# One transpose for both parts of q, the keys' diagonal tile by four scaled copies, the router's logits inside the attention, and a reordered slot loop

## The chip, the cores and the metric

The kernel runs as one program on one core of a Trainium2 chip. The time is device microseconds of that core from its first to its last instruction; lower is better. The core's engines are TensorE (PE in the rows; PEld is its weight load), VectorE (DVE), ScalarE (ACT), GpSimd (POOL) and SyncE (SP, which only issues DMAs). They run their own instruction streams in order and meet only at semaphores. The times of before come from three runs, and one further run was profiled.

## The reference

The input is `x` of 16 sequences, 128 tokens, 256 columns, in float32. Six blocks follow one another, each `x = layernorm(x + block(x))`:

```
L0_attn   q,k,v = x@w_attn + b;  causal softmax(q k^T / 4) v;  @w_proj + b      (16 heads of 16)
L0_xattn  per token a gated sum over 8 expert pairs of matrices
L0_ffn    attention without mask, scores * 2 sigmoid(q . scale_w); out * sigmoid(out@gate_w + gate_b) @ out_w
          x = ln(src + attn); logits = x @ moe_gate_w + moe_gate_b; top 2 of 8
          chosen = max index of the two; one expert's FFN (256 -> 512, layernorm, gelu, -> 256), times w1+w2; ln
L1_attn   attention with rotary embedding (band covers all 128 tokens)
L1_xattn  attention, keys and values from ctx_512
L1_ffn    6 of 8 gated experts and a shared one
```

## The kernel before, in words

**Stages.** `CAUSAL` attention (16 sequences, from 11 to 228 us), the first experts (to 590), `SCALED` attention (to 833), `routing` (to 893), `slots` (to 1060), `ROTARY` and `CROSS` attention in one pipeline of 32 sequences (to 1450), and the last experts (to 1678). A stage begins when all engines have left the one before it.

**Attention.** `attention` (line 326) runs a software pipeline. In one step `p` is the newest sequence (projected to q, k, v), `a` the one before it (scores and softmax), `c` the one before that (probabilities times values), and `l` the oldest (output projection and layernorm). `attention_steps` (line 78) calls `step` on every engine with these four, and the order inside each engine's `step` is written by hand. Every step of the steady part does the same work.

**Precision.** Each of q and k is split in a high part (rounded to float32r) and a low part (the rest). The 16 heads lie in four groups `g` of four heads. `kparts` holds, for each head, 16 columns of high part and 16 of low part, so that 4 heads give 128 rows when TensorE transposes them into bank `QKB`. `qhigh` and `qlow` hold the high and the low part of q, each written twice per head (128x512), and are transposed to banks `VB` and `OTB`; ScalarE scales both into `qhT` and `qlT` (lines 569, 571). `kdiag` is the keys' block-diagonal tile: ScalarE copies the 32 rows of heads 0 and 1 of each group, VectorE those of heads 2 and 3 (`keep_kT`, line 416); all else in it was set to zero once by a memset (line 741). `scores(a, g)` multiplies `qhT` and `qlT` with `kdiag` (lines 527, 528) and fills one of two banks.

**Order on TensorE in a step of before** (lines 430 to 507): transposes of `kparts`, of `qhigh`, of `att` of `l` (waits for VectorE's `att`, line 700), of `qlow`; transposes of probabilities 0 and 1 of `c`; output product of `l`; transposes of `x` of `p`; `scores` 0 and 1 of `a`; values 0 of `c`, probabilities 2; q and k of `p` (line 482); values 1, probabilities 3; `scores` 2; v of `p` (line 497); values 2 and 3; `scores` 3; transposes of the output `oT` of `c`.

**Around it.** VectorE takes the row maximum of each score bank (`row_max`, line 712), copies transposed probabilities out (`keep_probs`, line 708), makes q and k from `QKB` (lines 642 to 670), the low part of k (line 680), the denominators and `att` (lines 695, 700), and the layernorm. ScalarE does the exponentials (line 554). GpSimd makes `qlow` (line 754) and, for `SCALED`, the affine part of the layernorm into `xo` (lines 762, 765). SP stores `xo` to `xr_dram`.

**Routing.** `routing` (line 1043) loads the rows from `xr_dram`, and in four groups transposes them, copies them out and multiplies them with `wlog` on TensorE (lines 1065 to 1072, 1156 to 1165). VectorE then adds the bias and runs a chain of small instructions from line 1098 to line 1142, each waiting for the one before. GpSimd copies `x2` into `rows` at the start of the stage (line 1172), and after line 1138 scatters the rows with 16 indirect DMAs.

**Slots.** `slots` (line 1186) takes 23 tiles of 128 routed rows through one expert each, again as a pipeline of four (`x`, `a`, `c`, `d` from new to old). For `a` VectorE makes the statistics of the hidden layer (lines 1379 to 1381), for `c` the residual `res` and its statistics (lines 1402 to 1405), for `d` the two last normalisations (lines 1369 to 1374, and `z`, line 1391). Each statistic becomes a reciprocal root on GpSimd: `rs1` for `a`, `rs2` for `c`, `rs3` for `d`. GpSimd also makes `w1`, `xw` and `xpb` for `c` (lines 1249 to 1254) and scatters `z`.

## Time and profile before

| what | us |
|---|---|
| median of three runs (1672.72 to 1676.49) | 1676.02 |
| the profiled execution: its own time | 1680.01 |
| the profiled execution: its span | 1678.2 |
| TensorE busy | 1488.6 (89% of the span) |
| VectorE busy | 1198.6 (71%) |
| ScalarE busy | 789.1 (47%) |
| GpSimd busy | 423.7 (25%) |

The span runs from the first to the last instruction, and the time of the execution is 1.8 us longer. A busy TensorE isn't TensorE at its peak, as its matmuls are pipelined and their ends are modelled. Most of the argument rests on single steps of the pipelines, so the rows below are mostly lines of the timeline: start, duration, engine, line, operation, output<-inputs, count, and in brackets how long the engine had been idle and what ended that.

### The profile page before, as it was taken

How to read it: one execution, taken by the hardware profiler on the slowest of the kernel's cores; microseconds unless marked ns; L12 is line 12 of the kernel's file. 1: busy time of each engine (PE TensorE's matmuls, PEld its weight loads, DVE VectorE, ACT ScalarE, POOL GpSimd, SP SyncE). 2: the span in 40 equal slices, each digit the busy share in tenths (PEclk: the TensorE clock that was granted, in tenths of full speed). 3: DMA queues.
4: the chain of work that ended last, by engine and by line, in shares of the span. 5: the costliest groups of instructions: out<-in, count | busy, mean ns of one | idle time of the engine just before them, and what ended most of it. 6: DMA issues, size and time to landing. Idle time of an engine off the chain costs nothing. (4 is left out here: it accounts for less than half of the span.)

```text
span 1678.2 us, 29974 instructions
## 1 busy us (share of the span) xinstructions
PE 1488.6 (89%) x9738; PEld 1121.7 (67%) x9761; DVE 1198.6 (71%) x2550; ACT 789.1 (47%) x2075; POOL 423.7 (25%) x523
## 2 busy tenths in 40 slices
PE   6999989999999969999545888599999999769997
PEld 4666679988998946666443544366667777558886
DVE  4888864555455668888423777599999999677777
ACT  4677731222112147777312343476677777423332
POOL 2222131112020022222324777121222222340000
PEclk9999989999999989999757999799999999879999
DMA  5330010000000040000112211200001000000000
GB/s 174 125 115 15 1 52 26 25 12 25 12 25 13 0 201 11 11 11 11 50 71 84 62 59 42 110 20 20 20 30 30 21 20 11 1 1 1 13 14 26
DMA packets 37252, 65.81 MB, mean 39 GB/s; under 512 B 8068, under 2 KB 26501, under 8 KB 36364
## 3 DMA queue, kind: packets, MB, share of 16 engines
q1 hardware_dynamic: 33164, 51.82, 9.4%
q0 software_dynamic: 3968, 12.48, 2.0%
q8 instruction: 64, 1.05, 0.3%
q14 instruction: 56, 0.46, 0.1%
HBM read 45.54 MB, written 19.66 MB: 39 GB/s over the span
## 5 line engine op out<-in xcount | busy, mean ns | idle before, releaser
L554 ACT ACTIVATE probs<-bank,negmax 128x128 f32<-128x128 f32 x1024 | 289.1, 386 | 75.6 <-DVE negmax L712 75.6
L754 POOL TENSOR_TENSOR qlow<-qk,qhigh 128x512 fp32r<-128x512 f32 x64 | 82.2, 1284 | 539.9 <-ACT qhigh L598 539.9
L944 ACT ACTIVATE hid_high<-bank 128x512 fp32r<-128x512 f32 x128 | 76.7, 599 | 273.7 <-PE bank L899 273.7
L974 DVE SCALAR_TENSOR_TENSOR hid_low<-bank,hid_high 128x512 fp32r<-128x512 f32 x128 | 87.6, 689 | 140.1 <-ACT hid_high L944 137.6
L712 DVE TENSOR_REDUCE negmax<-bank 128x4 f32<-128x512 f32 x256 | 171.0, 683 | 12.7 <-PE bank L528 12.6
L708 DVE COPY probsT<-bank 128x512 f32<-128x512 f32 x256 | 169.6, 684 | 14.0 <-PE bank L427 12.2
L427 PE MATMUL bank<-ident,probs 128*128 128x128 f32 x1024 | 150.3, 280 | 0.0
L913 PE MATMUL bank<-wb_high,hid_high 128*128 128x256 f32 x512 | 144.3, 282 | 0.0
L915 PE MATMUL bank<-wb_high,hid_low 128*128 128x256 f32 x512 | 144.2, 282 | 0.0
L914 PE MATMUL bank<-wb_low,hid_high 128*128 128x256 f32 x512 | 144.1, 281 | 0.0
L527 PE MATMUL bank<-kdiag,qhT 128*128 128x512 f32 x256 | 129.7, 507 | 1.5 <-ACT probs L554 1.2
L427 PEld LDWEIGHTS bank<-ident,probs 128*128 128x128 f32 x1024 | 111.5, 141 | 25.4 <-issue 23.8
L543 PEld LDWEIGHTS bank<-probsT,v 128*32 128x32 f32 x2048 | 43.1, 108 | 89.6 <-issue 57.4
L543 PE MATMUL bank<-probsT,v 128*32 128x128 f32 x2048 | 99.1, 283 | 2.8 <-DVE probsT L708 0.8
L897 PE MATMUL bank<-xT_high,wa_high 128*128 128x512 f32 x256 | 101.2, 395 | 0.0
L528 PE MATMUL bank<-kdiag,qlT 128*128 128x512 f32 x256 | 101.0, 395 | 0.0
L898 PE MATMUL bank<-xT_low,wa_high 128*128 128x512 f32 x256 | 101.0, 395 | 0.0
L899 PE MATMUL bank<-xT_high,wa_low 128*128 128x512 f32 x256 | 101.0, 394 | 0.0
L482 PE MATMUL bank<-wqkv,xT 128*128 128x512 f32 x192 | 95.8, 623 | 4.3 <-ACT xT L578 4.3
L914 PEld LDWEIGHTS bank<-wb_low,hid_high 128*128 128x128 f32 x512 | 96.5, 188 | 1.3
L913 PEld LDWEIGHTS bank<-wb_high,hid_high 128*128 128x128 f32 x512 | 96.4, 188 | 1.3
L915 PEld LDWEIGHTS bank<-wb_high,hid_low 128*128 128x128 f32 x512 | 96.4, 188 | 0.0
(272 smaller groups left out, 3452.7 us busy)
## 6 DMA issues: line engine op xcount, KB each, us to landing
routed_dram<-fill POOLq DMA_DIRECT2D x1, 5934.0 KB, 21.0
t_row<-routed_dram SPq DMA_DIRECT2D x23, 258.0 KB
w_raw<-in_wa SPq DMA_DIRECT2D x8, 512.0 KB, 3.2
w_raw<-in_wb SPq DMA_DIRECT2D x8, 512.0 KB, 3.2
wa<-in_wa SPq DMA_DIRECT2D x1, 4096.0 KB, 12.1
wb<-in_wb SPq DMA_DIRECT2D x1, 4096.0 KB, 22.2
x<-x_dram SPq DMA_DIRECT2D x32, 128.0 KB, 2.1
wqkv<-in_wqkv SPq DMA_DIRECT2D x1, 2304.0 KB, 8.4
```

The costliest lines, as they stand in the source:

```text
L427: ins = pe.transpose(dst[:, k * P:(k + 1) * P], src_of(k), ident[:])
L527: pe.matmul(s[:], qhT[:, g, :], kdiag[:, g], start=a.stage != CAUSAL, stop=False)
L528: pe.matmul(s[:], qlT[:, g, :], kdiag[:, g], start=False, stop=True).then_inc(s_made, 1)
L543: ins = pe.matmul(OTB[HP * r:HP * (r + 1), g * P:(g + 1) * P], v[c.p][:, HG * g + r, :], probsT[g % 2][:, r, :], start=True, stop=True, sk ...
L554: ins = act.activation(probs[g][:, r, :], SB[g % 2][:, r * P:(r + 1) * P], ACT.Exp, bias=negmax[:, g, r:r + 1])
L708: dve.tensor_copy(probsT[g % 2][:].rearrange("p r q -> p (r q)"), PTB[g % 2][:]).then_inc(probsT_kept, 1)
L712: dve.tensor_reduce(negmax[:, g, :], SB[g % 2][:].rearrange("p (r k) -> p r k", r=HG), AX.X, ALU.max, negate=True).then_inc(max_kept, 1)
L897: pe.matmul(z[:], wah[u][:, k, w], xTh[:, k, cols(g)], start=k == 0, stop=False)
L898: pe.matmul(z[:], wah[u][:, k, w], xTl[:, k, cols(g)], start=False, stop=False)
L913: pe.matmul(o, hidh[i % 2][:, c, w], wbh[u][:, c, :], start=c == 0, stop=False)
L914: pe.matmul(o, hidh[i % 2][:, c, w], wbl[u][:, c, :], start=False, stop=False)
L915: ins = pe.matmul(o, hidl[i % 2][:, c, w], wbh[u][:, c, :], start=False, stop=c == HC - 1)
```

## The change

In the attention, q's high and low part go in one tile `qparts` (as `kparts`, by group: 64 columns high, 64 low), transposed once into `OTB`. ScalarE copies its upper 64 rows to both halves of `qhT`, VectorE the lower 64 to both halves of `qlT`. `kdiag` is written whole by four copies on ScalarE, one for each head of a group, of all 128 rows, with a per-partition scale of 1 or 0 (`headmask`, a new constant). The memset of `kdiag` goes. TensorE's order changes: q and k of `p` come before `scores` 0 and 1, `x` is transposed before the output product, and probabilities 2 before q and k.

For `SCALED` a fifth sequence `d` (the one behind `l`) is in the step: its `xo` is transposed, copied to `xrT` and multiplied with `wlog`, and ScalarE keeps the logits in `lg`. `routing` loses its transposes, copies and products. In `slots` the work of `a` moves ahead of that of `d` on VectorE and GpSimd.

```
@@ attention_pe, step(p, a, c, l, d)
                     if a:
                         pe.wait_ge(klow_kept, a.n + 1)
-                        transposes(QKB, heads(kparts), NG, qkT_made)
-                        pe.wait_ge(v_kept, a.n + 1)
-                        pe.wait_ge(high_kept, 2 * a.n + 2)
-                        transposes(VB, heads(qhigh), NG, qkT_made)
+                        transposes(QKB, rows_of(kparts), NG, qkT_made)
                     if l:
                         pe.wait_ge(att_kept, l.n + 1)
                         transposes(TL, lambda k: att[:, k * P:(k + 1) * P], KT, attT_made)
                     if a:
+                        pe.wait_ge(high_kept, 2 * a.n + 2)
                         pe.wait_ge(qlow_kept, a.n + 1)
                         wait(pe, oT_kept, a.n - 1)
-                        transposes(OTB, heads(qlow), NG, qkT_made)
+                        transposes(OTB, rows_of(qparts), NG, qkT_made)
                     if c:
                         probs_to_keys(c, 0)
                         probs_to_keys(c, 1)
+                    if d and d.stage == SCALED:
+                        pe.wait_ge(ln_done, d.n + 1)
+                        pe.wait_ge(v_kept, min(d.n + 4, NB * SCALED + NB))
+                        wait(pe, r_logit_kept, d.b)
+                        transposes(VB[:, D:2 * D], lambda k: xo[d.p][:, k * P:(k + 1) * P], KT, r_xT_made)
+                    if p:
+                        if p.stage in X_IN:
+                            pe.wait_ge(x_loaded[p.p], x_count(p))
+                        wait(pe, v_kept, p.n)
+                        (transposes of cx and x into VB)
                     if l and l.stage != SCALED:
                         product(l, wo[:, l.stage], proj_made)
                     if l and l.stage == SCALED:
                         product(l, gatew, gate_made)
-                    if p:
-                        (transposes of cx and x into VB, after wait(pe, qT_kept, 2 * p.n - 1))
-                    if a:
-                        scores(a, 0)
-                        scores(a, 1)
                     if c:
-                        weighted_values(c, 0)
                         probs_to_keys(c, 2)
-                    if l and l.stage == SCALED:
-                        pe.wait_ge(gated_done, l.b + 1)
-                        transposes(TL, lambda k: gated[:, k * P:(k + 1) * P], KT, gatedT_made)
                     if p:
                         pe.wait_ge(xT_kept, p.n + 1)
-                        for i in range(2):
-                            wait(pe, kT_kept[i], 2 * p.n)
+                        wait(pe, kT_kept, 4 * p.n)
                         (q and k of p)
+                    if a:
+                        scores(a, 0)
+                        scores(a, 1)
+                    if l and l.stage == SCALED:
+                        pe.wait_ge(gated_done, l.b + 1)
+                        transposes(TL, lambda k: gated[:, k * P:(k + 1) * P], KT, gatedT_made)
+                    if c:
+                        weighted_values(c, 0)
                     if c:
                         weighted_values(c, 1)
                         probs_to_keys(c, 3)
...
                     if a:
                         scores(a, 2)
+                    if d and d.stage == SCALED:
+                        pe.wait_ge(r_xT_kept, d.b + 1)
+                        for k in range(KT):
+                            ins = pe.matmul(VB[:, D:D + E], xrT[:, k, :], wlog[:, k, :], start=k == 0, stop=k == KT - 1)
+                        ins.then_inc(r_logit_made, 1)
@@ attention_act, step
                     if a:
                         for r in range(HG // 2):
-                            keep_kT(act.copy, r).then_inc(kT_kept[0], 1)
+                            act.activation(kdiag[:, :, r, :], QKB[:].rearrange("p (g k) -> p g k", g=NG), ACT.Copy, scale=headmask[:, r:r + 1]).then_inc(kT_kept, 1)
                     (attT of l)
-                    if a:
-                        act.wait_ge(qkT_made, 3 * a.n + 2)
-                        act.mul(qhT[:], VB[:], float(DK) ** -0.5).then_inc(qT_kept, 1)
-                        act.wait_ge(qkT_made, 3 * a.n + 3)
-                        act.mul(qlT[:], OTB[:], float(DK) ** -0.5).then_inc(qT_kept, 1)
-                    if c:
-                        softmax_numerators(c, 3)
                     (xT of p)
+                    if a:
+                        for r in range(HG // 2, HG):
+                            act.activation(kdiag[:, :, r, :], QKB[:].rearrange("p (g k) -> p g k", g=NG), ACT.Copy, scale=headmask[:, r:r + 1]).then_inc(kT_kept, 1)
+                        act.wait_ge(qkT_made, 2 * a.n + 2)
+                        for to in (slice(0, 64), slice(64, 128)):
+                            act.mul(qhT[to], OTB[0:64].rearrange("p (g q) -> p g q", g=NG), float(DK) ** -0.5).then_inc(qT_kept[0], 1)
+                    if c:
+                        softmax_numerators(c, 3)
+                    if d and d.stage == SCALED:
+                        act.wait_ge(r_xT_made, d.b + 1)
+                        act.copy(xrT[:].rearrange("p k n -> p (k n)"), VB[:, D:2 * D]).then_inc(r_xT_kept, 1)
                     (tanh of the gate, exponentials 0, gated transposed, exponentials 1)
...
-                        act.copy(kparts[:, :, 0, :], qk[:, 1]).then_inc(high_kept, 1)
-                        act.copy(qhigh[:], qk[:, 0].unsqueeze(2).broadcast_to([P, H, 2, DK])).then_inc(high_kept, 1)
+                        for k, parts in ((1, kparts), (0, qparts)):
+                            act.copy(parts[:, :, 0], qk[:, k].rearrange("p (g h) d -> p g h d", g=NG)).then_inc(high_kept, 1)
...
+                    if d and d.stage == SCALED:
+                        act.copy(lg[:, d.b, :], VB[:, D:D + E]).then_inc(r_logit_kept, 1)
@@ attention_dve, step
                     if a:
-                        dve.wait_ge(qkT_made, 3 * a.n + 1)
+                        dve.wait_ge(qkT_made, 2 * a.n + 2)
                         wait(dve, s_made, 4 * a.n)
-                        for r in range(HG // 2, HG):
-                            keep_kT(dve.tensor_copy, r).then_inc(kT_kept[1], 1)
+                        for to in (slice(0, 64), slice(64, 128)):
+                            dve.tensor_scalar(qlT[to], OTB[64:128].rearrange("p (g q) -> p g q", g=NG), float(DK) ** -0.5, None, ALU.mult).then_inc(qT_kept[1], 1)
-                dve.memset(kdiag[:].bitcast(F32).rearrange("p g r k -> p (g r k)"), 0.0).then_inc(kdiag_cleared, 1)
@@ attention_pool, step
-                        pool.tensor_tensor(qlow[:], qk[:, 0].unsqueeze(2).broadcast_to([P, H, 2, DK]),
-                                           qhigh[:].bitcast(F32), ALU.subtract).then_inc(qlow_kept, 1)
+                        pool.tensor_tensor(qparts[:, :, 1], qk[:, 0].rearrange("p (g h) d -> p g h d", g=NG),
+                                           qparts[:, :, 0].bitcast(F32), ALU.subtract).then_inc(qlow_kept, 1)
@@ routing: vector (the four additions of the bias become one; scalar and tensor lose transposes, copies, products)
+                    dve.tensor_tensor(lgb[:], lg[:], blog[:].unsqueeze(1).broadcast_to([P, NB, E]), ALU.add).then_inc(r_biased, 1)
@@ slots: gpsimd   before: c: w1, xw, xpb   d: rs3   a: rs1   d: scatter z   c: rs2
                  after:  a: rs1   c: w1, xw, xpb   d: rs3   d: scatter z   c: rs2
@@ slots: vector   before: d: ng, w3, statistics   a: statistics   c: token, rw   d: z   a: shift1   c: res, statistics
                  after:  a: statistics   d: ng, w3   a: shift1   d: statistics   c: token, rw   d: z   c: res, statistics
```

## Rows read from the trace of the kernel before

**Rows 1.** windows of one step each: length, busy us (instructions) of five engines, TensorE clock, DMA.

```profile
101.79:113.92 12.13, 12.13 (x91) 8.35 (x92) 10.53 (x21) 8.54 (x26) 3.44 (x4) 1.00 0.04 11
747.48:760.69 13.21, 12.53 (x94) 8.86 (x94) 11.71 (x26) 9.70 (x30) 3.98 (x5) 1.00 0.04 12
1155.01:1167.50 12.49, 11.96 (x88) 7.72 (x89) 11.71 (x23) 8.81 (x27) 2.67 (x3) 1.00 0.07 21
1355.91:1367.11 11.20, 10.72 (x89) 7.99 (x89) 10.59 (x21) 8.64 (x26) 2.67 (x3) 1.00 0.08 21
939.97:946.30 6.33, 5.56 (x22) 3.11 (x20) 4.72 (x16) 2.54 (x6) 4.63 (x7) 1.00 0.18 46
```

**Rows 2.** timeline of a ROTARY step, VectorE alone.

```profile
1152.25 1.48 DVE L680 TENSOR_TENSOR kparts<-qk,kparts 128x256 fp32r<-128x256 f32 x1
...
1153.65 0.68 DVE L712 TENSOR_REDUCE negmax<-bank 128x4 f32<-128x512 f32 x1
...
1155.30 1.42 DVE L418 CAST kdiag<-bank 32x512 fp32r<-32x512 f32 x2
...
1161.54 0.69 DVE L663 TENSOR_TENSOR tmpa<-bank,cosb 128x512 f32<-128x512 f32 x1 [0.40 <-PE bank L482]
...
1163.54 0.68 DVE L708 COPY probsT<-bank 128x512 f32<-128x512 f32 x1
```

**Rows 3.** the same step on TensorE, ScalarE and GpSimd.

```profile
1152.16 1.28 POOL L754 TENSOR_TENSOR qlow<-qk,qhigh 128x512 fp32r<-128x512 f32 x1 [9.83 <-ACT qhigh L598]
...
1155.28 0.60 PE L427 MATMUL bank<-ident,qlow 128*128 128x128 f32 x4
...
1155.71 1.04 PE L427 MATMUL bank<-ident,probs 128*128 128x128 f32 x8
...
1157.45 0.38 PE L427 MATMUL bank<-ident,x 128*128 128x128 f32 x2
...
1157.91 0.40 PE L528 MATMUL bank<-kdiag,qlT 128*128 128x512 f32 x1
...
1159.62 1.88 PE L482 MATMUL bank<-wqkv,xT 128*128 128x512 f32 x4
...
1161.44 0.43 PE L543 MATMUL bank<-probsT,v 128*32 128x128 f32 x8
```

**Rows 4.** durations (ns, min/median/max) of ScalarE instructions of 512 columns, by source line.

```profile
L418 ACT CAST kdiag<-bank x128: 559/577/578, 19.5 to 1434.2; 32x512 fp32r<-32x512 f32 x128
L1341 ACT ACTIVATE t_hn<-bank,t_shift,t_rs x23: 777/777/812, 903.7 to 1041.5; 128x512 f32<-128x512 f32 x23
```

**Rows 5.** timeline of a SCALED step.

```profile
748.63 0.73 POOL L765 TENSOR_TENSOR xo<-tmpb,n1b 128x256 f32<-128x256 f32 x1
...
751.43 0.41 DVE L636 SCALAR_TENSOR_TENSOR gated<-gth,att 128x256 f32<-128x256 f32 x1
...
754.04 0.43 PE L543 MATMUL bank<-probsT,v 128*32 128x128 f32 x8
...
757.75 0.50 PE L527 MATMUL bank<-kdiag,qhT 128*128 128x512 f32 x1
```

**Rows 6.** timeline from the end of SCALED through routing.

```profile
832.91 3.60 POOL L1172 COPY rows<-kept 128x4096 f32<-128x4096 f32 x1 [2.24 <-POOLq L792]
...
841.04 3.42 PE L1070 MATMUL bank<-wlog,r_xinT 128*128 128x8 f32 x16
...
858.17 0.29 DVE L1098 TENSOR_REDUCE r_v<-lg 128x16 f32<-128x128 f32 x1
```

**Rows 7.** timeline of a slots step.

```profile
948.63 0.24 POOL L1249 TENSOR_SCALAR t_w<-t_row 128x1 f32<-128x1 f32 x1
...
948.67 0.48 DVE L1369 SCALAR_TENSOR_TENSOR t_ng<-t_res,t_mv,n2g 128x256 f32<-128x256 f32 x1 [0.69 <-POOL t_rs L1276]
...
950.00 0.72 POOL L1254 TENSOR_TENSOR t_xpb<-t_row,n2b 128x256 f32<-128x256 f32 x1
```

**Rows 8.** timeline at the start of SCALED.

```profile
599.01 0.37 ACT L578 COPY xT<-bank 128x256 f32<-128x256 f32 x1 [20.08 <-DVE kdiag L741]
```

More of the change, by code:

```diff
@@ L78, in attention_steps @@
 def attention_steps(stages, step):
-    for i in range(NB * len(stages) + 3):
-        step(*(at(stages, i - back) for back in range(4)))
+    for i in range(NB * len(stages) + (4 if SCALED in stages else 3)):
+        step(*(at(stages, i - back) for back in range(5)))
 def program(nc, t, out):
@@ L414, in x_out @@
                 return xo[a.p][:] if a.stage in X_OUT else kept[:, a.b, :]
-            def keep_kT(copy, r):
-                rows = slice(HP * r, HP * (r + 1))
-                return copy(kdiag[rows, :, r, :], QKB[rows, :].rearrange("p (g k) -> p g k", g=NG))
             def stored(l):
@@ L764, in step @@
                         wait(pool, x_stored[l.p], stored(l))
+                        wait(pool, r_xT_made, l.b - 1)
                         pool.tensor_tensor(xo[l.p][:], tmpb[:, D:2 * D], n1b[:], ALU.add).then_inc(ln_done, 1)
                 for i in range(NB * len(stages) + 3):
-                    step(*(at(stages, i - back) for back in range(4)))
+                    step(*(at(stages, i - back) for back in range(5)))
                     if stages[0] == CAUSAL and i == 4:
@@ L1145, in _ @@
                 def _(act):
-                    for g in range(NGR):
-                        for k in range(KT):
-                            act.wait_ge(r_xT_made, g * KT + k + 1)
-                            wait(act, r_logit_made, g - 1)
-                            act.copy(xinT[g % 2][:, k, :], bank[2 * (g % 2) + k][:]).then_inc(r_xT_kept, 1)
                     act.wait_ge(r_step, R_DIFF)
@@ L1363, in step @@
                     def step(x, a, c, d):
+                        if a:
+                            n, i, turn = a
+                            first = chain(t_h, n * 3)
+                            dve.wait_ge(t_h_made, n + 1)
+                            first(lambda: dve.bn_stats(st[:], HB[i % 2][:]))
+                            first(lambda: aggregate(mvt, st))
+                            first(lambda: dve.tensor_scalar(var1[:], mvt[:, 1:2], EPS, None, ALU.add))
                         if d:
```

133 lines of the change are left out of this document (56 added, 77 removed).

## The prediction

> **What bounds the kernel now.** I read the page first: TensorE is busy for 89% of the span, VectorE for 71%. As busy shares are means over stages, the windows of one steady step of each pipeline come next [rows 1], then the timeline of a step, engine by engine [rows 2, 3, 5]. I measure each attention step from A, the start of the transposes of `att` on TensorE (in the ROTARY step 1155.01), to the next A. The steps last 12.13, 13.21, 12.49 and 11.20 us, and TensorE is busy in nearly all of that. But VectorE is busy for 11.71 of 12.49 us in ROTARY and for 10.59 of 11.20 in CROSS: two engines are close to full, and what joins them is a ring. TensorE fills a score bank, VectorE takes its maxima, ScalarE the exponentials; and A itself waits for VectorE, since from the last `row_max` (1153.65) through the denominators and `att` to A it is 1.36 us [rows 2]. So a TensorE instruction ahead of A can be removed without A coming sooner, and a delay of a score bank makes VectorE stand still and comes back in full.
>
> **The attention, what goes.** One group of four transposes goes in each step: its neighbour of the same size occupies TensorE from 1155.28 to 1155.71, so 0.43 us [rows 3]. It stands ahead of A, where the 1.36 us chain ends last, so I cost it at nothing; it was cover for that chain, and TensorE now waits there. What does help is on GpSimd. The low part of k takes VectorE 1.48 us and ends 0.29 after `qlow` ends (1152.16+1.28=1153.44, against 1153.73) [rows 2, 3]. With `qlow` half as large (some 0.7 us, more than half of 1.28, as `xo` of 128x256 takes 0.73 [rows 5]) that wait shrinks by about 0.7 us per step, in stages where VectorE was the last (ROTARY, CROSS, SCALED). Bounds: 0 to 1.1.
>
> **What is added.** ScalarE makes four copies of 512 columns for `kdiag` in place of two. One copy took 0.58 without a per-partition operand, and an activation of 512 columns with two of them 0.78 [rows 4]; with one I take the middle, 0.68 (bounds 0.58 and 0.78), 0.09 of it overlapped with the next. VectorE's two `kdiag` copies (1.42 us, from A+0.29) become two of `qlT`; same columns, source and output type, so I keep 1.42. But they wait for the one transpose of q, whose last part ends at A+0.87 (1155.28+0.60): 0.6 us later.
>
> **What is moved, in ROTARY.** On TensorE after A: q (0.27 to 0.70), eight probability transposes (from 1155.71, 1.04 long with 0.16 overlapped, so 0.88) to 1.57, then `x`, now ahead of the output product, from 1.57 to 1.95 (0.38) [rows 3]. The product (from 1155.71+0.88=1156.59 to `x` at 1157.45, so 0.86) and probabilities 2 follow; these reuse a bank that the first `keep_probs` must have read, which with `qlT` ahead of it ends at 0.9+1.42+0.69=3.0, so TensorE is through with them at A+3.5. ScalarE copies `xT` (0.37 for 256 columns [rows 8], 0.42 here) from 2.0, then the third and fourth `kdiag` copy, 0.59 and 0.68: done at A+3.6. Now q and k of `p` overwrite `QKB`, so they wait for that fourth copy: they start at A+3.62 and occupy 1.82 us (1159.62 to 1161.44) [rows 3], and only then, at A+5.44, comes `scores` 0; before it came at about A+2.6. A bank is full 0.72 after its first matmul (1158.31 less 1157.59, which is 0.14 behind the start of the transposes of `x` at 1157.45) [rows 3]. VectorE is done with its other work near A+4.9 and waits until A+6.2. From there it has no gap: two `row_max` and one `keep_probs` at 0.60 apiece (0.68 less 0.08 of overlap) to 8.0, the rotary arithmetic 2.00 (1161.54 to 1163.54) to 10.0, `keep_probs` 3 to 10.6, `row_max` 2 to 11.2, the low part of k to 11.9 (held by `qlow`, which starts after two ScalarE copies at 10.9 and ends at 11.6), the last `row_max`, and 1.36 more to the next A: 13.2 in place of 12.49 [rows 2]. That is +0.7 per step. In before, two `row_max` and a `keep_probs` lay beside q and k of `p`; now VectorE waits for q and k, then for a score bank, and does them after.
>
> CROSS has the same order and as little room on VectorE: +0.7. CAUSAL has room on VectorE (10.53 of 12.13 [rows 1]), so there TensorE's waits count: for A 0.45, for the first `keep_probs` (0.6 later) some 0.5, for the exponentials of bank 0 some 0.1, against 0.43 removed: +0.6. Bounds for all three: 0.2 (the kdiag copies at 0.58, `qlT` hidden) and 1.0.
>
> **SCALED.** The new transposes of `xo` wait for GpSimd, which ends `xo` at 748.63+0.73, A+1.88 (A is 747.48) [rows 5], where TensorE would be at 1.57; with 0.22 for the two themselves `x` is transposed only at 2.16 to 2.54 and, as above, q and k start at A+4.2 and `scores` 0 at 6.0, its bank full at 6.75. The transposes of `gated` now come right behind the scores and need `row_max` 0 and then `gated` (0.41 long, done at A+4.36 before [rows 5]): A+7.9, where TensorE arrives at 7.1. Then values 0 (0.36), the stretch from values 1 to `scores` 3 (754.04 to 757.75, 3.71), and four logit products. At TensorE's half clock 16 of them took 3.42 us [rows 6], 0.21 apiece, so 0.43 for four at the full one. `scores` 3 starts at 8.1+0.36+3.71+0.43=12.6; with 0.72 and 1.36 the next A is at 14.7 at least. VectorE's queue there, with the same shift, makes it up to 15.1. I take 14.9, +1.7 (bounds 0.8 and 2.2).
>
> **Sum over the attention.** All of `p` to `l` exist in 12 steps of CAUSAL, 12 of SCALED and 28 of the joint pipeline; I cost the ramps at nothing. 12 x 0.6 + 12 x 1.7 + 28 x 0.7 = 7.2 + 20.4 + 19.6 = +47 us.
>
> **Routing.** VectorE's chain begins at 858.17, GpSimd's first instruction of the stage at 832.91 [rows 6]. The transposes and products between go. The attention's end grows: `xo` is done at 830.67 (GpSimd's 2.24 us of idling ahead of 832.91), then two transposes, a copy, four products at the low clock and a copy, about 2.8, so the stage starts at 833.5 and the chain, after one addition of the bias (0.3), at 833.9: 24.3 less. The scatter needs GpSimd's copy (3.60, from 832.91) and the loads, both done before the chain is. VectorE's first small instructions run beside that copy; I add 1 for it: -23. Bounds -24.5 and -20.
>
> By the Trainium skill, "SBUF — State Buffer", section "SBUF: two separate sides", GpSimd and a VectorE instruction with two SBUF inputs hold a shared pair of ports exclusively for a whole instruction. The wait of the low part of k for `qlow` [rows 2, 3] agrees. By it the addition of the bias or the first comparison would wait for the copy's end, and the sum would be 2 us higher.
>
> **Slots.** A step is 6.33 us [rows 1], a chain over VectorE and GpSimd. The reorder puts the statistics of `a` in VectorE's wait for `rs2` (0.69 [rows 7]), and the wait for `rs1` (some 0.2) goes too. But GpSimd now does `w1`, `xw` and `xpb` between `rs1` and `rs3`, 2.09 us (948.63 to 950.72 [rows 7]). Counted from the end of `var1`, `rs1` is done at 0.63, `rs3` can start at 2.75 and ends at 3.35, while VectorE is ready for `z` at about 2.45 (an estimate: half of its 4.72 busy us [rows 1]). The new wait is 0.95: 6.33-0.69-0.2+0.95=6.4. Over 22 steps +2. Bounds: -20 (no such wait) and +7.
>
> **The rest.** The memset of `kdiag` held ScalarE's first `xT` of SCALED until 599.01, with TensorE's transposes done 1.5 us earlier [rows 8]: -1.5; at the other two stages the loads of `x` hide it. The extra constant is one small DMA: 0 to 0.5.
>
> **Sum.** 47-23+2-1.5=+25 on the profiled execution's own 1680.0 (span 1678.2 and 1.8 around it): 1705. The median of the runs is 4.0 lower than that execution, so 1701.
>
> **Rivals.** (1) The other sign: TensorE's own stream bounds the attention, and the reorder hides its waits. For it: TensorE is busy for 12.13 of 12.13 us in the CAUSAL step [rows 1]. Against: ends of matmuls are modelled, and A follows `att`. Place: the start of `scores` 0. If VectorE's and ScalarE's work ahead of it is short enough, the 0.43 pays for the waits and the attention is at +-0; then routing decides: 1676+2-23-1.5=1654. It turns at a mean growth of 0.43 us per step (22.5 over 52 steps). 0.17. (2) `rs3` isn't late, slots give 22 x 0.95=21 more: 1680. Against: GpSimd's order is fixed and 2.09 us long. 0.10. (3) Both: 1633, 0.05. (4) The waits multiply or lower TensorE's clock. At the upper bounds the attention costs 40 x 1.0 + 12 x 2.2=66 in place of 47, so 1720; and if one in ten of the 12 SCALED steps ran at 1.2 GHz, its 12.5 busy us would double, 15 more: 1735. Against: the granted clock is 1.00 (2.4 GHz) in slots steps in which TensorE is busy for 88% [rows 1]. 0.08. The forecast has 0.60, and its own range is 1685 to 1722. The range over all is 1650 to 1724: it takes in rival 2, most of the forecast's own and the upper half of rival 1. A measurement here tells 0.3% (5 us) from no change; faster 0.24, within it 0.08, slower 0.68.
>
> **What would show it.** Right: steps of about 12.7, 14.9, 13.2 and 11.9 us; VectorE idle before `row_max` 0 for some 1.2 us, released by TensorE; TensorE waiting for ScalarE's fourth `kdiag` copy before q and k, for `gated` and for `xo` in SCALED; the low part of k near 0.7 us; the chain of routing starting some 24 us earlier after the last `xo`; in slots `z` waiting for `rs3`. Wrong: q and k starting before A+3.2, or attention steps no longer than before; a slots step near 5.5 us.

## The result and the profile after

The changed kernel takes 1732.08 us (median of three runs, 1731.69 to 1733.39) against 1676.02: 3.4% slower, ratio 1.034, 95% interval 1.032 to 1.036. The prediction had the sign and not the size: 1701 us, own range 1685 to 1722, range over all cases 1650 to 1724. The profiled execution spans 1730.2 us, 52.0 more than before, at nearly the same mean granted clock (0.957, before 0.952), where the sum had 25 more.

The windows of one step each, from A to A as in [rows 1] (CAUSAL, SCALED, ROTARY, CROSS, and slots from `z` to `z`):

```profile
119.59:132.35 12.76, 11.90 (x89) 7.94 (x89) 10.30 (x21) 9.66 (x28) 2.88 (x4) 1.00 0.05 12
762.35:777.52 15.17, 13.16 (x97) 9.19 (x97) 11.00 (x26) 11.08 (x35) 3.42 (x5) 1.00 0.03 10
1255.02:1268.29 13.27, 11.50 (x85) 7.48 (x85) 11.08 (x23) 9.93 (x29) 2.12 (x3) 1.00 0.07 21
1404.24:1416.39 12.15, 11.05 (x86) 7.58 (x86) 10.02 (x21) 9.80 (x28) 2.12 (x3) 1.00 0.06 18
969.44:976.03 6.59, 5.29 (x21) 3.16 (x20) 4.44 (x16) 2.56 (x6) 4.85 (x7) 1.00 0.24 68
```

The four attention steps are 12.76, 15.17, 13.27 and 12.15 us long (forecast 12.7, 14.9, 13.2, 11.9; before 12.13, 13.21, 12.49, 11.20). TensorE is busy for 93, 87, 87 and 91% of them, where [rows 1] give 100, 95, 96 and 96%, and VectorE for fewer us in each; both wait more. ScalarE has 1.1 to 1.4 us more to do in a step; TensorE has more only in SCALED (0.6).

The same ROTARY step as in [rows 2, 3], A = 1255.02, from VectorE's, GpSimd's, ScalarE's and TensorE's timelines:

```profile
1252.88 0.72 DVE L698 TENSOR_TENSOR kparts<-qk,kparts 128x256 fp32r<-128x256 f32 x1
...
1252.59 0.73 POOL L770 TENSOR_TENSOR qparts<-qk,qparts 128x256 fp32r<-128x256 f32 x1 [11.14 <-ACT qparts L613]
...
1255.93 1.42 DVE L638 TENSOR_SCALAR qlT<-bank 64x512 fp32r<-64x512 f32 x2 [0.65 <-PE bank L430]
...
1257.29 1.27 ACT L585 ACTIVATE kdiag<-bank,headmask 128x512 fp32r<-128x512 f32 x2
...
1258.71 1.95 PE L477 MATMUL bank<-wqkv,xT 128*128 128x512 f32 x4
...
1260.10 0.79 PE L535 MATMUL bank<-kdiag,qhT 128*128 128x512 f32 x1
...
1261.16 1.29 DVE L730 TENSOR_REDUCE negmax<-bank 128x4 f32<-128x512 f32 x2 [1.18 <-PE bank L536]
```

`qlT` waits 0.65 for the late transposes of q; the second pair of `kdiag` copies ends at A+3.5; the q/k product starts at A+3.69 (forecast 3.62), and VectorE stands idle for 1.18 us ahead of `row_max` 0 (forecast 1.2), which starts at A+6.14 (forecast 6.2). The low part of k is down from 1.48 to 0.72. The chain is the one forecast. In the CROSS step (A = 1404.24), TensorE and VectorE show a wait that I had not forecast:

```profile
1410.29 0.50 PE L535 MATMUL bank<-kdiag,qhT 128*128 128x512 f32 x1 [0.16 <-ACT probs L565]
...
1411.06 0.69 DVE L730 TENSOR_REDUCE negmax<-bank 128x4 f32<-128x512 f32 x1 [0.20 <-PE bank L536]
```

Scores 1 waits for ScalarE's `probs`, the exponentials of bank 3 of the tile before, and VectorE then waits a second time, for bank 1. In SCALED (A = 762.35):

```profile
764.28 0.44 PE L430 MATMUL bank<-ident,xo 128*128 128x128 f32 x2 [0.18 <-POOL xo L782]
...
766.66 1.96 PE L477 MATMUL bank<-wqkv,xT 128*128 128x512 f32 x4 [0.42 <-ACT kdiag L585]
...
769.11 0.69 DVE L730 TENSOR_REDUCE negmax<-bank 128x4 f32<-128x512 f32 x1 [2.78 <-PE bank L536]
...
770.19 0.44 PE L430 MATMUL bank<-ident,gated 128*128 128x128 f32 x2 [0.65 <-DVE gated L654]
```

TensorE waits for `xo`, starts q and k at A+4.31 (forecast 4.2), waits for `gated` and transposes it at A+7.84 (forecast 7.9).

Routing answers [rows 6]: GpSimd's copy, the addition of the bias, the first instruction of the chain.

```profile
875.65 3.59 POOL L1161 COPY rows<-kept 128x4096 f32<-128x4096 f32 x1 [2.73 <-POOLq L809]
...
875.66 3.73 DVE L1092 TENSOR_TENSOR lgb<-lg,blog 128x128 f32<-128x128 f32 x1 [4.34 <-PEq L809]
...
879.42 0.28 DVE L1102 TENSOR_REDUCE r_v<-lgb 128x16 f32<-128x128 f32 x1
```

The slot loop answers [rows 7]: VectorE's idle time ahead of all 23 `z`, and GpSimd's last two instructions ahead of one of them.

```profile
  POOL t_rs L1255: 28.1, 23
...
974.66 0.71 POOL L1250 TENSOR_TENSOR t_xpb<-t_row,n2b 128x256 f32<-128x256 f32 x1
...
975.34 0.55 POOL L1255 TENSOR_TENSOR t_rs<-t_var,minus_half 128x1 f32<-128x1 f32 x1
```

To see where the 52 us are, I take the same instructions as landmarks in both timelines:

```
landmark                        before     after   stretch grew by
first att of CAUSAL              39.5      42.6      +3.1
last att of CAUSAL              215.6     226.3      +7.5
first att of SCALED             628.0     640.8      +2.2
last att of SCALED              818.4     859.3     +28.1
first r_v of routing            858.2     879.4     -19.7
first z of slots                913.9     937.1      +2.0
last z of slots                1052.8    1079.8      +3.8
first att of ROTARY            1092.0    1121.9      +2.9
last att of CROSS              1451.1    1506.6     +25.7
end of the span                1678.2    1730.2      -3.5
```

### The profile page after: what moved, and what is told of

The parts are those of the page before. It is cut to its first block and busy times, and to the rows that moved or that the text cites. A ratio compares the mean times of both kernels' runs of the same rounds, so it can differ in the third digit from the quotient of the medians.

```text
span 1730.2 us, 29627 instructions
## 1 busy us (share of the span) xinstructions
PE 1470.5 (85%) x9504; PEld 1092.2 (63%) x9505; DVE 1157.1 (67%) x2544; ACT 860.4 (50%) x2227; POOL 389.8 (23%) x523
## 5 line engine op out<-in xcount | busy, mean ns | idle before, releaser
L770 POOL TENSOR_TENSOR qparts<-qk,qparts 128x256 fp32r<-128x256 f32 x64 | 46.9, 733 | 644.3 <-ACT qparts L613 644.3
L535 PE MATMUL bank<-kdiag,qhT 128*128 128x512 f32 x256 | 142.0, 555 | 11.0 <-ACT probs L565 10.1
L638 DVE TENSOR_SCALAR qlT<-bank 64x512 fp32r<-64x512 f32 x128 | 88.8, 694 | 45.8 <-PE bank L430 43.7
L477 PE MATMUL bank<-wqkv,xT 128*128 128x512 f32 x192 | 104.3, 669 | 11.9 <-ACT kdiag L585 10.5
L554 PE MATMUL bank<-probsT,v 128*32 128x128 f32 x2048 | 89.2, 280 | 11.1 <-DVE probsT L726 11.1
## 6 DMA issues: line engine op xcount, KB each, us to landing
wa<-in_wa SPq DMA_DIRECT2D x1, 4096.0 KB, 11.9
```

Source lines behind the costliest of these rows:

```text
L477: ins = pe.matmul(QKB[:], xT[:, k, :], wqkv[:, p.stage, k, 0:2 * D], start=k == 0, stop=k == KT - 1)
L535: pe.matmul(s[:], qhT[:, g, :], kdiag[:, g], start=a.stage != CAUSAL, stop=False)
```

## The experiments

Each ran with the kernel before on the same chip in between (its medians there are 1675.3 to 1677.9), and its ratio is to those runs. The steps are read as the distance between starts of `att` on VectorE.

```
kernel                         us      ratio (95% interval)       CAUSAL SCALED ROTARY CROSS
before                       1676.0    1                           12.13  13.22  12.50  11.21
changed                      1732.1    1.034 (1.032 to 1.036)      12.76  15.16  13.27  12.15
e1 order only                1715.0    1.023 (1.020 to 1.027)      12.42  14.64  13.37  11.33
e2 changed, scores first     1737.3    1.036 (1.033 to 1.039)      13.39  14.64  13.42  12.21
e3 logits only               1658.7    0.989 (0.986 to 0.992)      12.13  13.48  12.50  11.22
e5 copies divided anew       1720.3    1.029 (1.025 to 1.033)      12.90  13.95  13.35  11.71
e6 low k ahead of low q      1659.8    0.992 (0.989 to 0.995)      12.13  12.80  12.19  10.87
e9 changed, q ahead of att   1712.1    1.021 (1.017 to 1.025)      12.32  15.16  12.83  11.72
e10 ScalarE load ahead       1728.8    1.031 (1.026 to 1.035)      13.10  14.15  13.54  11.90
e11 ScalarE load behind      1681.9    1.004 (1.001 to 1.006)      12.13  13.84  12.50  11.21
e13 e9, xo later             1696.6    1.013 (1.010 to 1.015)      12.33  14.12  12.83  11.73
e14 e13, gated later         1688.0    1.008 (1.005 to 1.010)      12.33  13.66  12.83  11.73

                                                              slots step, z to z
before / changed                                                6.31 / 6.49
e4 slot loop only            1681.6    1.002 (1.000 to 1.004)      6.55
e7 slot loop, xw on ScalarE  1664.8    0.993 (0.991 to 0.996)      5.78
e8 e3+e5+e6+e7               1684.5    1.006 (1.004 to 1.009)
e12 e3+e6+e7                 1633.8    0.973 (0.969 to 0.978)
e15 e14+e6+e7                1669.8    0.996 (0.995 to 0.998)
```

**e1, the order alone.** In the kernel before:

```
  x(p) transposed ahead of the output product; ScalarE's xT behind qhT
- scores 0, scores 1, values 0, probs 2, gated, q/k(p), values 1
+ probs 2, q/k(p), scores 0, scores 1, gated, values 0, values 1
+ values 0 of c also wait for qhT and qlT of the next sequence (their sources lie in the bank that values 0 overwrite)
```

The changed kernel has that last wait too. TensorE never stands idle for it in e1 or in the changed kernel.

> The kernel before with one thing of the change: TensorE's order of the attention step (x ahead of the output product, probabilities 2 and the q/k product of p ahead of scores 0 and 1, gated and values 0 behind them), with ScalarE's copy of xT moved up to match. All copies of kdiag, qhT and qlT stay as before. Theory 1 (the order is the cost: VectorE stands still until the score bank that now comes behind q and k): the q/k product starts near A+2.9, row_max 0 near A+5.5 instead of A+4.3, and most of the growth is there: CAUSAL +0.4, SCALED +1.2, ROTARY and CROSS +0.7, in all +35 to +45, so about 1715 us. Theory 2 (ScalarE's added copies are the cost, as they hold both q and k and the scores; the order alone is harmless): every step within 0.2 us of before, 1670 to 1684 us.

1715.0 us, theory 1's number. But the steps tell more than the sum: SCALED +1.42 and ROTARY +0.87, CAUSAL +0.29 and CROSS only +0.12. In SCALED, VectorE and TensorE show the order's two waits, with no logits there:

```profile
759.50 0.69 DVE L716 TENSOR_REDUCE negmax<-bank 128x4 f32<-128x512 f32 x1 [2.12 <-PE bank L529]
...
760.58 0.44 PE L428 MATMUL bank<-ident,gated 128*128 128x128 f32 x2 [0.65 <-DVE gated L640]
```

So the order is most of the cost in SCALED, and nearly none of it in CROSS, where the changed kernel loses 0.95.

**e2, the old order in the changed kernel.**

```
- probs 2, q/k(p), scores 0, scores 1, gated, values 0, values 1
+ scores 0, scores 1, values 0, probs 2, gated, q/k(p), values 1
  ScalarE: xT behind probabilities 3 again
```

> The changed kernel with TensorE's old order put back in the middle of the attention step: scores 0 and 1, values 0, probabilities 2 and the transposes of gated ahead of the q/k product, and ScalarE's xT behind probabilities 3 again. The four kdiag copies, the single transposes of q and the logits within the attention stay. Theory 1 (order): row_max 0 comes about 1.1 us earlier, and the steps fall back to 0.1 to 0.3 above before: 1685 to 1697 us. Theory 2 (copies): the scores can't start before ScalarE has made four kdiag and two qhT copies, A+4.3, 0.8 earlier than now, and the q/k product then ends 2 us later; the steps fall by 0.1 to 0.4 only: 1715 to 1727 us.

1737.3 us, above both theories: the old order helps in SCALED alone (14.64 for 15.16), and CAUSAL is even 0.63 longer than with the new one. In its CROSS step (ScalarE, then TensorE twice; the last line is of the step before):

```profile
1429.63 1.20 ACT L582 ACTIVATE qhT<-bank 64x512 fp32r<-64x512 f32 x2
...
1430.89 0.50 PE L534 MATMUL bank<-kdiag,qhT 128*128 128x512 f32 x1 [0.54 <-ACT qhT L582]
...
1419.85 0.51 PE L534 MATMUL bank<-kdiag,qhT 128*128 128x512 f32 x1 [0.44 <-ACT probs L564]
```

Scores 0 waits for ScalarE's sixth copy and scores 1 for the exponentials behind that. Both theories had treated ScalarE's copies as a delay of scores 0 only. With six copies there, either order is bad: scores first wait for them and hold q and k; q and k first go on after the fourth copy and hold the scores.

**e3, the logits alone**, with xo's transposes off the path:

```
  ... values 0, probs 2,
+ transposes of xo (behind the wait for xT)
  gated, q/k(p), ..., scores 2,
+ logits product
```

> The kernel before with the logits moved into the SCALED attention, and nothing else of the change, except that the transposes of xo stand behind probabilities 2, where xo is long made, and not ahead of the transposes of x, and that ScalarE copies xrT behind the exponentials of bank 0. Routing as in the changed kernel. Theory 1: routing gives its 21.6 us in full, the SCALED step grows by TensorE's added 0.22+0.43 us at most and the attention's end by 2.8: -10 to -16, 1660 to 1666 us. Rival (the added work costs as much as in the changed kernel, since ScalarE and TensorE have no room in SCALED): step +1.5 or more over 12 steps, 1672 us or above.

1658.7 us, a little better than theory 1 gave; SCALED grows by 0.26 a step, and routing gives its gain. Placed like this, that part of the change was worth 19 us by itself.

**e4, the slot loop alone**, the changed kernel's loop in the kernel before.

> The kernel before with the slot loop of the changed one, nothing else. Theory (rs3 is held on GpSimd by w1, xw and xpb, and VectorE's z waits for it): the step goes from 6.31 to 6.49 us as in the changed kernel, +4 to +6 in all: 1680 to 1682 us. Rival (the loop's growth in the changed kernel is due to what routing or the loads left behind, and the reorder by itself gains its rs2 wait): a step near 5.6 us, 1660 us.

1681.6 us, as the theory had it: 6.55 us a step, and the reorder is a small loss in either kernel.

**e5, the copies divided anew**, nothing late:

```
- ScalarE: kdiag 0, 1, attT, qhT, qlT, probs 3     VectorE: kdiag 2, 3, ...
+ ScalarE: kdiag 0, 1, attT, kdiag 2, 3, qlT, probs 3     VectorE: qhT, ...
```

> The kernel before, with the work between ScalarE and VectorE divided another way and nothing made later: all four 32-row copies of kdiag on ScalarE, qhT on VectorE (one instruction of 512 columns, its source transposed ahead of A as before), qlT on ScalarE. ScalarE has five copies of 512 columns in place of four, VectorE one in place of two. Theory A (what the changed kernel's copies cost is ScalarE's load ahead of the scores: each further copy of 0.6 us is paid): the steps grow by up to 0.5 us, 1690 us or more. Theory B (the cost is that q is transposed late and that VectorE still has its 1.42 us, and starts them 0.6 us later; ScalarE has room for one copy more): VectorE's queue is 0.7 us shorter, and steps bound by it fall by 0.3 to 0.7: ROTARY and CROSS 12.0 and 10.7, in all 15 to 30 us less, 1648 to 1663 us.

1720.3 us. I had weighed theory B heavily enough to build on it in e8, and it fell: VectorE has 0.7 us less to do, and every step is 0.5 to 0.85 longer, more than theory A had. In its CROSS step (A = 1393.54), ScalarE and TensorE:

```profile
1394.44 1.18 ACT L418 CAST kdiag<-bank 32x512 fp32r<-32x512 f32 x2
...
1396.14 1.14 ACT L554 ACTIVATE probs<-bank,negmax 128x128 f32<-128x128 f32 x4
...
1397.33 0.50 PE L527 MATMUL bank<-kdiag,qhT 128*128 128x512 f32 x1 [0.18 <-ACT probs L554]
```

The exponentials of bank 3 start at A+2.60 in place of A+1.71 (1357.62 and A = 1355.91 in before's timeline); their end frees the second score bank, scores 1 starts at A+3.79 (A+3.25 in before), and behind it come values 0, probabilities 2 and q and k.

**e10 and e11, the same load ahead and behind.**

```
  ScalarE: kdiag 0, 1, attT, qhT, qlT,
+ (e10) two copies of wo to a spare tile
  probs 3, xT,
+ (e11) two copies of wo to a spare tile
  probs 0, probs 1, ...
```

> The kernel before with two needless ScalarE copies of 512 columns (some 1.0 us together) in each attention step, behind qlT and ahead of the exponentials of bank 3. Theory P (the second score bank is only free once ScalarE has made probabilities 3, so all that stands ahead of them on ScalarE from A on is on the path of scores 1, values 0 and the q/k product; this is what the other division of the copies showed): scores 1 starts 0.5 to 0.7 us later, steps grow by 0.4 to 0.7, +25 to +40 us, 1700 to 1716 us. Rival (that run grew for another reason, kdiag itself being late): within 8 us of before.

> The same two copies, but behind the copy of xT, where ScalarE waits 1.5 us for row_max 0. Theory P: they lie in that wait, steps grow by less than 0.15 us, within 6 us of before. Rival (ScalarE is simply too full, wherever the work stands): as much growth as with the copies ahead.

1728.8 and 1681.9 us. Ahead, 1.03 us of ScalarE (1.15 less its overlap) lengthens the steps by 0.97, 0.93, 1.04 and 0.69: more than theory P's number, close to one for one. Its CROSS step (A = 1406.01):

```profile
1407.76 1.15 ACT L574 COPY spare<-wo 128x512 f32<-128x512 f32 x2
...
1408.79 1.17 ACT L555 ACTIVATE probs<-bank,negmax 128x128 f32<-128x128 f32 x4
...
1410.01 0.50 PE L528 MATMUL bank<-kdiag,qhT 128*128 128x512 f32 x1 [0.58 <-ACT probs L555]
```

Behind, it costs nothing in CAUSAL, ROTARY and CROSS. In SCALED it costs 0.62: I had taken the 1.5 us gap from CROSS, but SCALED has 0.4 us of gaps there (0.15 ahead of `gth`, 0.25 ahead of `probs`, in before's timeline), and TensorE waits for `gated`. e11, SCALED:

```profile
755.71 1.14 ACT L582 COPY spare<-wo 128x512 f32<-128x512 f32 x2
...
756.75 0.41 ACT L586 ACTIVATE gth<-gz 128x256 f32<-128x256 f32 x1
...
757.67 0.44 PE L428 MATMUL bank<-ident,gated 128*128 128x128 f32 x2 [0.40 <-DVE gated L640]
```

Place decides here, not ScalarE's share (47% of the span).

**e6, qlow behind the low part of k.**

```
+ pool.wait_ge(klow_kept, p.n + 1)
  pool.tensor_tensor(qlow[:], ...)
```

> The kernel before, with one wait more: GpSimd starts qlow only when VectorE's low part of k is done. Nothing is removed. Theory (the low part of k lasts 1.30 to 1.48 us because it runs beside qlow, and its time is on VectorE's path to A): it falls to 0.42 us, qlow ends 0.5 us later, still ahead of its transposes; ROTARY and CROSS steps fall by 0.6 to 0.9, CAUSAL by 0 to 0.4, in all 20 to 30 us, 1648 to 1658 us. It would also say that the gain which the prediction gave to the narrower qlow was there to be had without the change. Rival (the duration of the low part of k is hidden: TensorE's stream sets the step, or qlow's later end now delays A): within 5 us of before, 1672 to 1683 us.

1659.8 us by one wait, 16 less than before and short of the 20 to 30 expected. A CROSS step of before, and of e6 (GpSimd's `qlow`, VectorE's low part of k):

```profile
1363.95 1.28 POOL L754 TENSOR_TENSOR qlow<-qk,qhigh 128x512 fp32r<-128x512 f32 x1 [8.54 <-ACT qhigh L598]
...
1364.21 1.30 DVE L680 TENSOR_TENSOR kparts<-qk,kparts 128x256 fp32r<-128x256 f32 x1
```

```profile
1352.95 0.41 DVE L680 TENSOR_TENSOR kparts<-qk,kparts 128x256 fp32r<-128x256 f32 x1
...
1353.53 1.27 POOL L755 TENSOR_TENSOR qlow<-qk,qhigh 128x512 fp32r<-128x512 f32 x1 [8.39 <-DVE kparts L680]
```

One behind the other they last 0.41 and 1.27; side by side 1.30 and 1.28. But of the 0.89 us that VectorE gets back, a step gives 0.34 in CROSS, 0.31 in ROTARY, 0.42 in SCALED, and 0 in CAUSAL.

**e9, q ahead of att in the changed kernel.**

```
  transposes of kparts
+ transposes of qparts
  transposes of att
- transposes of qparts
```

> The changed kernel with the single transposes of q (and their wait for the low part of q) ahead of those of att, not behind them: nothing else. They then lie in TensorE's wait for att (0.56 us in CROSS), as the removed group did before the change. Theory L (the lateness of q is a term of the cost: VectorE stands idle for 0.65 us ahead of qlT, and x, ScalarE's second pair of kdiag copies and q and k come 0.43 later): every step falls by 0.3 to 0.5 us, 20 to 30 us in all, 1702 to 1712 us. Rival (VectorE's idle time is only moved: the scores still come behind four kdiag copies, two qhT copies and the q/k product): within 6 us of the changed kernel, 1726 to 1738 us.

1712.1 us. CAUSAL, ROTARY and CROSS fall by 0.44, SCALED by nothing. There, TensorE (A = 755.49):

```profile
757.42 0.44 PE L430 MATMUL bank<-ident,xo 128*128 128x128 f32 x2 [0.63 <-POOL xo L782]
```

The wait for `xo` has swallowed it.

**e13 and e14, xo and gated off the path.**

```
  e13:  probs 0, probs 1,
-   transposes of xo
    x(p), gate product, probs 2,
+   transposes of xo
  e14:  scores 1,
-   transposes of gated
    values 0, values 1,
+   transposes of gated
```

> The changed kernel with q transposed ahead of att (e9), and TensorE's transposes of xo behind probabilities 2, where xo is long made, and not ahead of x, where TensorE waits for GpSimd for 0.63 us (in the changed kernel 0.18 to 0.42, as q stood there). Only SCALED has them. Theory X (that wait swallowed e9's gain and sets the step): x, ScalarE's xT and second pair of kdiag copies and the q/k product come 1.0 us earlier, SCALED falls from 15.16 to 14.2, 13 to 15 us in all, 1697 to 1700 us. Rival G (the transposes of gated and the wait for them set the step): it falls by less than 0.3, 1707 to 1713 us.

> e13 with the transposes of gated behind values 0 and 1, which then fill TensorE's 0.64 us of waiting for gated. Theory G in part: values 0 and 1, probabilities 3 and so VectorE's queue no longer wait for gated, SCALED falls by 0.3 to 0.6 more, 4 to 8 us against e13. Rival (ScalarE's exponentials of bank 1 wait for gated's copy and take the gain back): within 0.1 us of e13's step, or longer.

1696.6 and 1688.0 us: 1.04 of the SCALED step hung on `xo` (0.63 of waiting, 0.22 for the transposes, and what they held back), 0.46 on `gated`.

**e7, GpSimd relieved in the slot loop.**

```
- pool.tensor_scalar(xw[:], x1r, w1[:], None, ALU.mult)
+ act.activation(xw[:], rowt[i][:, 0:D], ACT.Copy, scale=w1[:])
```

> The kernel before with the slot loop of the changed one, in which GpSimd no longer makes xw (0.94 us; ScalarE makes it with w1 as its scale) so that only w1 and xpb stand between rs1 and rs3. Theory (rs3 on GpSimd is the whole cost of the reorder): z's wait falls from 1.5 to about 0.5 us, a step from 6.49 to 5.6, and the slot stage by 15 to 20 us against the slot order alone: 1660 to 1665 us. Rival (xw on ScalarE delays the gelus or hn, or rs2 behind the scatter takes the place of rs3): a step of 6.2 or more, 1674 us or above.

1664.8 us against 1681.6 with GpSimd's `xw`, and a step of 5.78. VectorE's idle time ahead of its 23 `z`:

```profile
  POOL t_rs L1262: 13.9, 23
```

It was 28.1 in the changed kernel. So what GpSimd does ahead of `rs3` made the reorder a loss. Half of the wait remains, with `w1` and `xpb` still there; that these hold it was not run by itself.

**e8, e12 and e15, parts together.** Each also has routing's copy of x2 on ScalarE.

> The four together that should each help: the kernel before with the logits within the attention (off the path, as in e3), the other division of the copies (e5), qlow behind the low part of k (e6), the slot loop with xw on ScalarE (e7), and routing's copy of x2 on ScalarE in place of GpSimd, so that the addition of the bias doesn't last 3.7 us. If the parts add up: 18 + 22 + 20 + 16 + 3.4 less what e5 and e6 share (both shorten VectorE's queue; TensorE's own stream is 11.2 to 12.1 us in a step) = 60 to 70 less, 1608 to 1620 us. If TensorE's stream becomes the bound as soon as VectorE is relieved: 1625 to 1635 us.

> The kernel before with what helped or should help: logits within the attention behind probabilities 2 (e3), qlow behind the low part of k (e6), the new slot loop with xw on ScalarE (e7), and routing's copy of x2 on ScalarE in place of GpSimd. If the parts add up: 18 + 16 + 11 + 3.4 = 48 less than before, 1624 to 1632 us. If the low part of k and the added logits share VectorE's room in SCALED: 1632 to 1640 us.

> e14 with the slot loop of e7, routing's copy of x2 on ScalarE and qlow behind the low part of k: the changed order with everything mended that the runs found. If the order's own cost and ScalarE's load remain: the slots give 15, routing 3.4, the low part of k 0.3 us in each of 58 steps at most: 1660 to 1675 us, still above e12 (1633.8). If it comes to 1640 or less, what remains of the order costs nothing.

e12 takes 1633.8 us, 2.7% less than before, and beats both kernels. The whole is 41 us, where the parts add up to 48: 18, 16 and 11 as e3, e6 and e7 had them, and 3.4 for routing's copy, which is an estimate. SCALED stays at 13.48, where e6 by itself had 12.80 and e3 13.48, so e6's gain there is lost behind the logits. With e5's division on top (e8) it loses 50 us again, and e8 is far above the 1608 to 1635 that were expected of it. e15, the changed order with all that was mended, stays 36 us above e12: what remains is the order's own wait and ScalarE's copies, which I didn't part further. The low part of k, ahead of q's here too, gives e15's CROSS step 0.20 against e14 and the other three at most 0.02. e12's routing (ScalarE's copy, the bias, the chain):

```profile
835.54 3.60 ACT L1161 COPY rows<-kept 128x4096 f32<-128x4096 f32 x1 [0.28 <-PEq L820]
...
835.57 0.29 DVE L1103 TENSOR_TENSOR lgb<-lg,blog 128x128 f32<-128x128 f32 x1 [4.34 <-PEq L820]
...
835.90 0.29 DVE L1113 TENSOR_REDUCE r_v<-lgb 128x16 f32<-128x128 f32 x1
```

## Why the prediction was right or wrong

It was right on the sign and on most of the mechanism, and wrong on the sum: 52 us on the profiled execution for 25. Of the 27 us between them, some 24 are in the attention.

**The step that failed** is the count: "All of p to l exist in 12 steps of CAUSAL, 12 of SCALED and 28 of the joint pipeline; I cost the ramps at nothing." By the landmarks the attention (without SCALED's tail, which routing's stretch holds) grew by 69.5, memset's gain already in it, for a forecast of 45.5. With the measured growths the forecast's own counts give 12 x 0.63 + 12 x 1.95 + 12 x 0.77 + 16 x 0.95 = 55.4. The other 16 us (with memset's 1.5) are in three full steps more than counted (3.3, less 1.2 for one step of 13.30 in before's CAUSAL), and mostly in the ramps: 3.1, 3.7 (2.2, and memset's 1.5) and 2.9 ahead of the first `att` of the three pipelines, 0.6, 3.1 and 0.6 while they run out. The second step of CAUSAL on TensorE and VectorE, and the first `xT` of SCALED on ScalarE:

```profile
21.61 3.65 PE L477 MATMUL bank<-wqkv,xT 128*128 128x512 f32 x4 [2.07 <-ACT kdiag L585]
...
25.98 1.38 DVE L730 TENSOR_REDUCE negmax<-bank 128x4 f32<-128x512 f32 x2 [5.21 <-PE bank L536]
...
608.16 0.37 ACT L582 COPY xT<-bank 128x256 f32<-128x256 f32 x1 [18.52 <-PE bank L430]
```

TensorE waits 2.07 us for the second pair of `kdiag` copies, which in a full step of ROTARY is hidden: in a ramp little lies beside the new chain. But that q and k take 3.65 us there, and 1.95 in a full step, is not the chain. It is TensorE's clock, which rival 4 had named. e13 and e14 have the same code in CAUSAL; here are that product and the window from 21.60 to 25.00 us, first in e13, then in e14:

```profile
21.76 1.95 PE L479 MATMUL bank<-wqkv,xT 128*128 128x512 f32 x4 [1.95 <-ACT kdiag L587]
21.60:25.00 3.40, 3.24 (x10) 1.55 (x10) 0.57 (x1) 1.06 (x3) 0.00 (x0) 1.00 0.79 320
...
21.70 3.55 PE L479 MATMUL bank<-wqkv,xT 128*128 128x512 f32 x4 [1.95 <-ACT kdiag L588]
21.60:25.00 3.40, 3.29 (x4) 1.33 (x5) 0.00 (x0) 1.00 (x2) 0.00 (x0) 0.51 0.79 320
```

After the same idle 1.95 us the granted clock was 1.00 (2.4 GHz) in one and 0.51 (nearly all at 1.2 GHz) in the other, and the first `att` came at 41.0 and at 42.6. The changed kernel was granted 0.50 from 21.7 to 25.1, before 1.00 in its whole first ramp. So about half of the 3.1 us there is the clock, and it is not lost in every execution. In the three ramps TensorE was busy at the lower level for 3.4, 9.4 and 9.8 us, and in before for 0, 6.0 and 6.8; half of the differences, 1.7, 1.7 and 1.5, is an estimate of what that cost. Of the 9.7 us ahead of the first `att` that is 4.9. Another 0.5 is that the first `x` reached TensorE at 11.33 and not at 10.79; the extra constant may be the cause, as it was 11.33 to 11.60 in the kernels that load it and 10.79 to 11.27 in those that don't. That leaves some 4 us for the longer chain, which is argued from the waits and wasn't run by itself.

**The sizes of the terms.** Counted in the 12, 12 and 28 steps they add 8 us more.
- CAUSAL +0.63 (0.6) and ROTARY +0.77 (0.7) were right. In ROTARY e1 gives the order 0.87, e9 the late q 0.44 and e6 the shorter low part of k some -0.3; they don't add up to 0.77, as each was measured against another kernel.
- CROSS +0.95 (0.7). The wait of scores 1 for the exponentials of bank 3 was missing; e5 and e10 show that what stands ahead of these on ScalarE is paid. e1 gives CROSS 0.12 for the order: I had priced it by the same story as ROTARY, and it has another.
- SCALED +1.95 (1.7, bounds 0.8 and 2.2). The waits for `xo` and `gated` came where they were forecast; e13 and e14 price them at 1.04 and 0.46.
- The low part of k was credited with "about 0.7 us per step". In the kernel before, e6 shows 0.31 to 0.42, and 0 in CAUSAL. VectorE's instruction did shrink, from 1.48 to 0.72; but another strand of the ring, over ScalarE and TensorE, must be only some 0.3 shorter than VectorE's (argued from e6's steps, not run by itself). By that measure the credit was too large, and like the missing wait behind ScalarE that made the forecast too low. What the shorter instruction gave within the changed kernel no run shows.
- The removed group of transposes was worth nothing, as said: TensorE waits for `att` instead (0.37 ahead of 1255.02).
- One `kdiag` copy takes 0.69 (median of 128), between the bounds at the value taken, 0.68. Two `qlT` take the 1.42 of the copies they replace.

**Routing**: -19.7 for -23. The addition of the bias lasts 3.73 us for 0.3, where I had put 1 us for such a collision, and the last `xo` comes 1.3 later behind its `att`. Part of the size is the clock again: the stretch from the last `att` of SCALED to the chain took 39.7 us in before, at a granted clock of 0.52, and in e1, which has the same routing, 31.7 at 0.66; in the eight profiled kernels with that routing it lies between 31.7 and 40.2. By the Trainium skill, "SBUF — State Buffer", section "SBUF: two separate sides", a VectorE instruction with two SBUF inputs and a GpSimd one that reads SBUF share a port pair that one holds for its whole length; the prediction put that at 2 us more and left it out of the sum. The trace agrees with the page: the addition starts 0.01 behind GpSimd's copy and ends 0.15 after it, and lasts 0.29 when ScalarE makes the copy (e12). e6 agrees too: beside `qlow` the low part of k ends 0.28 us behind it.

**Slots**: +5.8 for +2 (bounds -20 and +7). The mechanism was as forecast, all 23 `z` wait for `rs3`; the step grew by 0.17 (forecast 0.1), and the stretch from the chain's start to the first `z` by 2.0. The forecast's wait was 0.05 too long in its own terms (3.35 less 2.45 is 0.90), 1 us in all. Rival 2 needs `rs3` in time, and it wasn't; e7, with half of its delay gone, takes 0.77 us a step less than e4, 17 us in all.

**The memset**: -1.5, right: the first `xT` of SCALED ends its wait 0.72 us after the stage's first instruction (607.44), and before 2.3 after (599.01 less 596.75).

**The rest**: -3.5 in the last stage, whose code is unchanged. It was forecast at 0. The same code takes between 219.5 and 227.1 us in the 17 profiled kernels, before being at the upper end with 227.1, so the difference lies within the spread of single executions.

**The rivals.** Rival 1 (TensorE's stream bounds, attention at 0) fell: TensorE's busy share is down in every step. Rival 4 came nearest in time, 1735, and had 0.08. Its clock did fall, but in the ramps and not in the SCALED steps for which it was priced: the granted clock is 1.00 in all five windows of full steps. The attention grew by its 66 us and more, but the growth was in the ramps and in CROSS and SCALED, not at the upper bounds of all steps; that 1735 came near is luck.

## What to carry to other kernels

Where two engines are near full, look for the release of each buffer in the ring: here ScalarE's last exponentials free a score bank, and each 0.1 us put ahead of them costs 0.07 to 0.1 us a step, on an engine that is busy for 47%, while behind them it was free in three pipelines of four. Price a lengthened chain in the ramps as well, with the clock that TensorE may lose there; with 16 tiles in a stage they made over a quarter of the loss, about a third of it by the clock. And judge the parts of a change apart: of this one the logits, with their transposes off the path, were worth 19 us, and the slot loop became worth 11 with one more instruction moved. A stage whose code is the same in two profiles is worth comparing first, as it shows how far single executions differ.

## What the runs showed of the hardware

A small VectorE addition of 128x128 took 3.73 us beside GpSimd's copy of 128x4096, and 0.29 without. The low part of k took 1.30 us beside `qlow`, and 0.41 ahead of it, while `qlow` took 1.28 and 1.27: only one of the two pays. ScalarE took 0.69 us for 128x512 with one per-partition operand; without one it took 0.60 for 128x512 (`qhT` of before), 0.59 for 64x512 and 0.58 for 32x512 [rows 4], so fewer partitions save next to nothing. VectorE likewise took 0.68 for 128x512 and 0.69 for 64x512 and 32x512. TensorE's product of q and k took 1.95 us at a granted clock of 1.00 and 3.55 at 0.51, behind the same wait in the same code.
